# GAT stages of a graph network: edges held channels first in one buffer, leaky relu as a linear part and relus, projection ahead of the segment sum, attention weights broadcast by transfers

### What does this kernel compute?

```python
h = relu(_graph_norm(x, ...))                 # N = 50000 rows of C = 64
xl = (h @ Wl).reshape(N, H, C)                # H = 4 heads
xr = (h @ Wr).reshape(N, H, C)
ee = (ea @ We).reshape(-1, H, C)
f = leaky_relu(xl[src] + xr[dst] + ee, 0.2)
logits = einsum('ehc,hc->eh', f, att)
m = segment_max(logits, dst); a = exp(logits - m[dst])
alpha = a / segment_sum(a, dst)[dst]
out = segment_sum(xl[src] * alpha[:, :, None], dst)
return out.mean(axis=1) + bias                # edges are sorted by dst; each node has a self loop
```

### What does the change do?

The gather now writes into one buffer `HT`, tile after tile, which is turned in place: the relu with the norm's scale and bias is ScalarE's, as it takes the transposes out of PSUM. With leaky(z) = 0.2 z + 0.8 relu(z), the logits become a linear part, computed by matmuls with folded weights (`line` on the edge attributes, `linh` on the channels), and a part from two relus. Edge and self projections have banks of their own, and the edge projection is two matmuls for each half, on the channels and on the attributes, which are padded with zeros to 128 rows. The softmax stores alpha to DRAM. The values stage loads it back, each head's row broadcast to 64 partitions, takes source minus destination with one matmul, multiplies, projects all heads to 64 channels, scans those 64 channels in place, and one small matmul per tile turns back and adds the self term. The loops are written out. Less `starts`, less the rows of the norm's coefficients (`ABrow`).

```diff
-                m["edges"] = w.enter_context(nc.sbuf_tensor(f"edges{b}", [P, TILES, 2 * C], F32))
-                m["alpha"] = w.enter_context(nc.sbuf_tensor(f"alpha{b}", [P, TILES, H], F32))
+                m["HT"] = w.enter_context(nc.sbuf_tensor(f"edge_channels{b}", [P, EP], F32))
...
+        for r, sign in enumerate((1.0, -1.0)):
+            for k in range(2):
+                step(nc.vector.tensor_scalar(m["wdiff"][r * C:(r + 1) * C, k * C:(k + 1) * C],
+                                             ident[r * C:(r + 1) * C, r * C:(r + 1) * C], sign, None, ALU.mult))
...
+            step(nc.vector.tensor_copy(wrow[0:C, :], ident[0:C, 0:C]))
+            step(nc.vector.tensor_copy(wrow[C:P, :], wmean[C:P, C:P]))
+            for n, (of, to) in enumerate(((wl2, w["linh"]), (wes, w["line"]))):
+                step(nc.vector.tensor_tensor(prod[:, n, :], of[:, b, :], m["attrow"][:, b, :], ALU.mult))
+                step(nc.vector.tensor_reduce(to[:, :], prod[:, n, :].rearrange("p (h c) -> p h c", c=C), AX, ALU.add))
+            step(nc.vector.tensor_scalar(w["line"][:, :], w["line"][:, :], SLOPE, None, ALU.mult))
+            step(nc.vector.tensor_scalar(w["linh"][0:C, :], w["linh"][0:C, :], SLOPE, None, ALU.mult))
+            step(nc.vector.tensor_scalar(w["linh"][C:P, :], w["linh"][C:P, :], -SLOPE, None, ALU.mult))
+            step(nc.vector.tensor_scalar(w["att"][:, :, :], w["att"][:, :, :], 1.0 - SLOPE, None, ALU.mult))
...
-                    pool.indirect_dma_start(m["edges"][:, t, side * C:(side + 1) * C], None, table[:, :],
+                    at = t * P + side * C
+                    pool.indirect_dma_start(m["HT"][:, at:at + C], None, table[:, :],
...
 def gat_logits(nc, block, held, a, m, b):
...
+    RING = 4
     with ExitStack() as ctx:
+        EA = [ctx.enter_context(nc.sbuf_tensor(f"{stage}_attributes{k}", [P, CH], F32)) for k in range(RING)]
+        RS = [ctx.enter_context(nc.sbuf_tensor(f"{stage}_self{k}", [P, 2, CH], F32)) for k in range(2)]
+        D = [ctx.enter_context(nc.sbuf_tensor(f"{stage}_apart{k}", [P, 2, CH], F32)) for k in range(2)]
...
+        HT, banks = m["HT"], m["bank"]
+        turn_bank, self_bank, edge_bank, logit_bank = banks[0:2], banks[2:4], banks[4:6], banks[6:8]
+        def chunk(c):
+            return HT[:, c * CH:(c + 1) * CH]
+        @block.sync
+        def _(sp):
+            def load(c):
+                k = c % RING
+                if c >= RING:
+                    sp.wait_ge(ze, 2 * (c - RING) + 2)
+                sp.dma_start(EA[k][0:DE, :], a["ea16T"][:, c * CH:(c + 1) * CH]).then_inc(loaded[k], 16)
+            sp.wait_ge(blank, RING)
+            for c in range(RING - 1):
+                load(c)
+            for c in range(NCH):
+                if c + RING - 1 < NCH:
+                    load(c + RING - 1)
+                sp.wait_ge(kept, c + 1)
+                sp.dma_start(m["logits_row"][:, c * CH:(c + 1) * CH], LR[c % 2][:, :]).then_inc(stored[c % 2], 16)
+            for k in range(2):
+                sp.wait_ge(stored[k], 16 * (NCH // 2))
+        @block.tensor
+        def _(pe):
+            def turn(c):
+                k = c % 2
+                pe.wait_ge(m["landed"][k], GATHERED * (c // 2 + 1))
+                if c >= 2:
+                    pe.wait_ge(hidden, c - 1)
+                for j in range(CT):
+                    t = c * CT + j
+                    last = nc.tensor.transpose(turn_bank[k][:, j * P:(j + 1) * P], HT[:, t * P:(t + 1) * P], m["ident"][:, :])
+                last.then_inc(turned, 1)
+            def project(c):
+                pe.wait_ge(hidden, c + 1)
+                for f in range(2):
+                    if c:
+                        pe.wait_ge(rs, 2 * c + f - 1)
+                    nc.tensor.matmul(self_bank[f][:, :], m["wself"][:, f * P:(f + 1) * P], chunk(c),
+                                     start=True, stop=True).then_inc(zs, 1)
+                pe.wait_ge(loaded[c % RING], 16 * (c // RING + 1))
+                if c >= 2:
+                    pe.wait_ge(kept, c - 1)
+                nc.tensor.matmul(logit_bank[c % 2][0:H, :], m["line"][:, :], EA[c % RING][:, :], start=True, stop=False,
+                                 skip_group_check=True)
+                nc.tensor.matmul(logit_bank[c % 2][0:H, :], m["linh"][:, :], chunk(c), start=False, stop=False,
+                                 skip_group_check=True)
+                for f in range(2):
+                    if c:
+                        pe.wait_ge(apart, 2 * c + f - 1)
+                    nc.tensor.matmul(edge_bank[f][:, :], m["wz"][:, f * P:(f + 1) * P], chunk(c), start=True, stop=False)
+                    nc.tensor.matmul(edge_bank[f][:, :], m["wes"][:, b, f * P:(f + 1) * P], EA[c % RING][:, :],
+                                     start=False, stop=True).then_inc(ze, 1)
+            def logits(c):
+                for f in range(2):
+                    pe.wait_ge(apart, 2 * c + f + 1)
+                    last = nc.tensor.matmul(logit_bank[c % 2][0:H, :], m["att"][:, f, :], D[c % 2][:, f, :],
+                                            start=False, stop=f == 1, skip_group_check=True)
+                last.then_inc(logit, 1)
+            turn(0)
+            for c in range(NCH):
+                if c + 1 < NCH:
+                    turn(c + 1)
+                project(c)
+                if c:
+                    logits(c - 1)
+            logits(NCH - 1)
+        @block.scalar
+        def _(act):
+            def hide(c):
+                act.wait_ge(turned, c + 1)
+                nc.scalar.activation(chunk(c), turn_bank[c % 2][:, :], ACT.Relu, bias=m["AB"][:, 1:2],
+                                     scale=m["AB"][:, 0:1]).then_inc(hidden, 1)
+            def rectify(c):
+                for f in range(2):
+                    act.wait_ge(zs, 2 * c + f + 1)
+                    if c >= 2:
+                        act.wait_ge(apart, 2 * (c - 2) + f + 1)
+                    nc.scalar.activation(RS[c % 2][:, f, :], self_bank[f][:, :], ACT.Relu,
+                                         bias=m["eem"][:, f:f + 1]).then_inc(rs, 1)
+            def keep(c):
+                act.wait_ge(logit, c + 1)
+                if c >= 2:
+                    act.wait_ge(stored[c % 2], 16 * (c // 2))
+                nc.scalar.activation(LR[c % 2][:, :], logit_bank[c % 2][0:H, :], ACT.Identity,
+                                     bias=m["lin0"][:, 0:1]).then_inc(kept, 1)
+            hide(0)
+            for c in range(NCH):
+                if c + 1 < NCH:
+                    hide(c + 1)
+                rectify(c)
+                if c:
+                    keep(c - 1)
+            keep(NCH - 1)
         @block.vector
         def _(dve):
+            for k in range(RING):
+                nc.vector.memset(EA[k][:, :], 0.0).then_inc(blank, 1)
+            for c in range(NCH):
                 for f in range(2):
+                    dve.wait_ge(rs, 2 * c + f + 1)
+                    dve.wait_ge(ze, 2 * c + f + 1)
+                    if c >= 2:
+                        dve.wait_ge(logit, c - 1)
+                    nc.vector.scalar_tensor_tensor(D[c % 2][:, f, :], edge_bank[f][:, :], 0.0, RS[c % 2][:, f, :],
+                                                   ALU.max, ALU.subtract).then_inc(apart, 1)
...
-            act.wait_ge(back, 1)
+            act.wait_ge(done, 1)
             for g in range(RG):
-                nc.scalar.activation(alpha[:, g * RT:(g + 1) * RT, :].rearrange("p t h -> p h t"),
-                                     banks[2 + g][:, 0:H * RT].rearrange("p (h t) -> p h t", h=H), ACT.Copy)
+                act.dma_start(m["alpha_row"][:, g * RT * P:(g + 1) * RT * P].rearrange("h (t p) -> t h p", p=P), L[:, g, :, :]
+                              ).then_inc(written, 16)
+            act.wait_ge(written, 16 * RG)
...
 def gat_values(nc, block, held, m, b):
...
+    RING = 3
     table = m["T"][b + 1]
     with ExitStack() as ctx:
+        def bufs(name, n, *shape, dt=F32):
+            return [ctx.enter_context(nc.sbuf_tensor(f"{stage}_{name}{k}", list(shape), dt)) for k in range(n)]
+        AL = bufs("alpha", RING, P, 2, CH)
+        CB = bufs("goes_on", RING, C, CH, dt=BF16)
+        V = bufs("weighted", 2, P, 2, CH)
+        OE = bufs("out", 2, P, CT, C)
...
+        HT, banks = m["HT"], m["bank"]
+        diff_bank, unit_bank, row_bank = banks[0:2], banks[2:4], banks[4:6]
+        LOADED = 16 * (H + 1)
         @block.sync
         def _(sp):
+            for c in range(NCH):
+                k = c % RING
+                at = slice(c * CH, (c + 1) * CH)
+                if c >= RING:
+                    sp.wait_ge(weighted, c - RING + 1)
+                    sp.wait_ge(summed, c - RING + 1)
+                for h in range(H):
+                    r, f = h % 2, h // 2
+                    sp.dma_start(AL[k][r * C:(r + 1) * C, f, :], m["alpha_row"][h, at].partition_broadcast(C)
```

(183 more changed lines are left out.)

217 lines of the change are left out of this document (18 added, 199 removed).

### What does the profiler show before the change?

The page is one execution under the profiler, slowest core; times in us unless marked ns, Lnnn a source line. Parts: engine busy times, 40 slices in busy tenths (PEclk is TensorE's granted clock), DMA queues, the critical chain, the costliest instruction groups (busy, mean ns, idle before and its releaser), DMA issues. The chain is left out here.

```text
span 2941.8 us, 33186 instructions
## 1 busy us (share of the span) xinstructions
PE 1796.9 (61%) x7392; PEld 1206.3 (41%) x7392; DVE 1849.8 (63%) x2611; ACT 887.1 (30%) x1482; POOL 1770.4 (60%) x1687
## 2 busy tenths in 40 slices
PE   2356995763799746799955599900045543333976
PEld 2256331211799635633311598800011123333655
DVE  8844985547999633499855999949811123332556
ACT  3324774442000002477743000012222221111544
POOL 7677777770577767777771377734567747773000
PEclk8678998886555567899977555555566665556988
DMA  7456111120111185611111011158722220012547
GB/s 248 154 176 226 33 31 29 28 28 8 29 43 45 35 350 197 227 32 32 31 28 14 20 40 45 44 204 340 302 71 55 51 35 25 32 34 91 190 159 269
DMA packets 120369, 296.39 MB, mean 101 GB/s; under 512 B 41152, under 2 KB 67528, under 8 KB 120192
## 3 DMA queue, kind: packets, MB, share of 16 engines
q1 hardware_dynamic: 44252, 129.03, 12.8%
q10 hardware_dynamic: 22964, 107.69, 10.2%
q0 software_dynamic: 53104, 59.19, 8.6%
HBM read 191.47 MB, written 110.13 MB: 103 GB/s over the span
## 5 line engine op out<-in xcount | busy, mean ns | idle before, releaser
L880 POOL DMA_INDIRECT edges<-table_x,gidx x800 | 790.9, 989 | 277.5 <-issue 263.8
L1370 POOL DMA_INDIRECT table_x<-gv_out,sidx x400 | 402.7, 1007 | 328.7 <-DVE gv_out L1332 202.4
L1285 PE MATMUL bank<-wout,gv_summed 128*128 128x64 f32 x1600 | 344.8, 405 | 13.1 <-DVE gv_summed L1324 13.1
L1285 PEld LDWEIGHTS bank<-wout,gv_summed 128*128 128x128 f32 x1600 | 327.8, 312 | 39.8 <-issue 37.4
L1112 PE MATMUL bank<-gl_z_edge,att 128*4 128x512 f32 x400 | 220.5, 688 | 133.7 <-DVE gl_z_edge L962 132.6
L1421 PE MATMUL bank<-ident,eh_gathered 128*128 128x128 f32 x200 | 47.8, 383 | 356.8 <-DMA eh_gathered<-table_h,gidx 356.8
L1370 POOL DMA_INDIRECT table_mean<-em_out,sidx x200 | 200.2, 1001 | 87.8 <-issue 62.0
L1324 DVE TENSOR_TENSOR_SCAN gv_summed<-gv_goes_on,gv_summed,bank 128x512 f32<-128x512 bf16 x200 | 244.6, 1265 | 0.0
L1396 POOL DMA_INDIRECT eh_gathered<-table_h,gidx x200 | 188.8, 944 | 70.1 <-issue 62.4
L1275 PE MATMUL bank<-ident,gv_weighted 128*128 128x128 f32 x800 | 185.8, 411 | 21.5 <-DVE gv_weighted L1315 21.5
L1541 PE MATMUL bank<-w2a,em_summed 65*128 65x65 f32 x400 | 91.8, 421 | 173.5 <-DVE em_summed L1515 173.5
(11 more groups left out here) (201 smaller groups left out, 3784.5 us busy)
## 6 DMA issues: line engine op xcount, KB each, us to landing
h_sum<-in_x SPq DMA_DIRECT2D x26, 960.0 KB, 6.3
gb_rows<-table_x ACTq DMA_DIRECT2D x26, 960.0 KB
table_x<-gb_next ACTq DMA_DIRECT2D x26, 960.0 KB, 8.5
h_more<-table_x SPq DMA_DIRECT2D x26, 960.0 KB, 8.7
edges<-table_x,gidx POOLq DMA_INDIRECT x800
gv_goes_on<-cont_row SPq DMA_DIRECT2D x100, 128.0 KB, 3.0
table_x<-h_out ACTq DMA_DIRECT2D x13, 960.0 KB, 3.8
ts_rows<-table_x ACTq DMA_DIRECT2D x13, 960.0 KB, 8.0
```

Of the source, the lines that this page charges most:

```text
L880: pool.indirect_dma_start(m["edges"][:, t, side * C:(side + 1) * C], None, table[:, :], bass.IndirectOffsetOnAxis(ap=m["gidx"][:, t, side: ...
L1285: last = nc.tensor.matmul(banks[4 + k][:, j * C:(j + 1) * C], Y[k][:, f, j * P:(j + 1) * P], m["wout"][:, f, :], start=f == 0, stop=f == 1)
L1370: pool.indirect_dma_start(table[:, :], bass.IndirectOffsetOnAxis(ap=m["sidx"][:, t:t + 1], axis=0), OE[k][:, j, :], None, bounds_check=N - ...
```

### What were the times without the change?

| | |
|---|---|
| median of 3 | 2945.13 us (2940.56 to 2950.41) |
| profiled execution, its time and its span | 2943.47 us, 2941.8 us |
| PE busy | 1796.9 us (61%) |
| DVE busy | 1849.8 us (63%) |
| ACT busy | 887.1 us (30%) |
| POOL busy | 1770.4 us (60%) |
| mean granted TensorE clock | 0.708 of full speed |

### Faster or slower?

New time over old: 1.0629, so slower.

The changed kernel takes 3129.96 us, the median of four executions (3128.73 to 3133.74), against 2945.2 us for the kernel before: a ratio of 1.0629, 95% interval 1.0609 to 1.0649, or 185 us more. The profiled execution took 3130.04 us.

A forecast was written before the change was run, and what follows sets the result against it. The prediction took PE, at ten matmuls a chunk, to bound the logits stages: 2945 + 47 (first block's logits) + 99 (second block's) + 9 (both values stages) = 3100 us, range 3050 to 3185.

The forecast's parts named there:

- PE bound from end to end: Logits stages: fifty chunks on PE take 452 us, more than the rest of the gather, so PE sets the whole stage.
- The chunk was forecast at 9.05 us: Logits stages: ten matmuls of 512 columns, 8.6 us, with four transposes of 0.11, about 9.05 us; before, six matmuls.
- +146 had been forecast: Logits stages of both blocks: end at 742 in place of 695 us, +47, and 1695 in place of about 1596, +99.
- the values stage and the way of alpha through DRAM: Values stages: fill, alpha's way through DRAM and a low PE clock together cost +9 us for both blocks.
- The reason for expecting little gain: Values stage: GpSimd is full too, 182 scatters in 240 us with only issue time between, so lighter VectorE gains little.
- The low PE clock that was feared there: Values stages: a low PE clock would cost time, counted within the +9 us for both blocks, with no separate size.
- the backlog: First block's logits: gathered edges waiting at 283 us, worked off by about 400 with PE and VectorE full, before waiting for GpSimd.
- The gain that the lighter VectorE could have given: Matmul under 0.6 us: logits 25 us earlier in each block, 10 us from each values stage, 2875 us; faster: chance 0.05.

### Why was the prediction right in its mechanism, and where its size was off?

The main cause of the 185 us is the number of matmuls in the logits stages. The split of the leaky relu into a linear part and relus, and edge projections of their own banks, gave PE ten matmuls with 512 columns a chunk in place of six, and the stage went from the gather's pace to PE's: 9.55 us a chunk with PE busy 20.00 of 20 us, against 10.1 us for the eight gathers of a chunk, which had begun some 150 us earlier. With the leaky relu alone put back whole, two matmuls fewer, the kernel took 2931.96 us, 0.9953 of before (0.9937 to 0.997). With one matmul more a chunk it took 3216.32 us, and each chunk 0.86 us more. With six matmuls and the change's light VectorE work (the linear part and the edges' attributes left out) it took 2875.19 us, less than before the change. The count of matmuls is not the only thing that can set the stage, though: with six matmuls and the leaky relus on VectorE again it took 2942.78 us, since the gather itself then became slower (1144 in place of 944 ns for one instruction).

Point by point:

- The stage was forecast as PE bound from end to end. That held: no idle time in a chunk, and the softmax starts 126 us behind the first block's last gather.
- The chunk was forecast at 9.05 us, ten matmuls of 0.86 and four transposes of 0.11; it took 9.55. This term was mis-sized. The 0.86 came from two matmuls of one kind in a row; in the chunk the ten took 9.06 us. The 0.46 us more came at four steps between matmuls with 128 output columns and matmuls with 4, about 0.09 us each, and in the first edge matmul, 0.10 us (the last section has the rows). Times 100 chunks, 0.5 us is 50 us, and the logits stages came out at +193 us where +146 had been forecast (both with the stages' earlier or later starts counted in).
- For the values stage and the way of alpha through DRAM, +9 us had been forecast for both blocks; the stretches from softmax to the last scatter came out 5.6 and 3.5 us shorter, so this term was mis-sized too. From the softmax's load to the first scatter it took 63.6 us in the first block against 63.1 before, so the softmax with alpha's way through DRAM took only 0.5 us more, and a scatter took 1.29 in place of 1.32 us. That the sum came within 30 us of the measured time is in part luck: the logits were 47 us too low in it and the values stages 18 us too high. The reason for expecting little gain held: GpSimd's scatters fill the stage. With half of them left out in the changed kernel, a values stage fell from 272 to 214 us and the time to 3012.03 us.
- The low PE clock that was feared there did not come. The clock rose, as the last section shows.
- What carried the forecast was reading the logits stage by its two parts: the backlog, in which PE was already full before the change, and the rest, in which the gather was the limit. VectorE's share of the span fell from 63% to 38%, and none of it came back as time, because in both stages another engine (PE, GpSimd) was already as full.
- The gain that the lighter VectorE could have given stood behind the matmuls: the gather ended 16 us earlier in the first block, with PE far behind it.

The Trainium skill (FP8 and Floating Point Precision, TensorE Precision Notes) says that a true float32 matmul is four passes through the array; by that page four times 512 columns at 2.4 GHz are, as an estimate, 0.85 us. The trace agrees: 0.86 us in a row of one kind.

### What carries over to other kernels?

Rewriting an elementwise step as a sum of linear parts and relus moves work from VectorE to PE, at the price of whole matmuls: count 512-column passes a chunk ahead and after, against the stage's slowest engine, and take the matmul's price from a mix like the new one, not from a run of equal ones. A matmul with 4 output columns cost as much as one with 128 (592 ns a record on `line` and `att`, and on `wes`), and in the kernel before one on 80 rows as much as one on 128 (593 ns on `wedge`); so the 16 attributes, padded with zeros to 128 rows, are paid as whole matmuls. Work saved on an engine pays only if no other engine is as full in that stage.

### What did the runs show of the hardware that was not expected?

A step between matmuls of different widths cost time on PE here. In a chunk of the changed kernel, the four steps between 128 and 4 output columns (self projection to `line`, `linh` to `wz`, `wes` to `att`, `att` to the transposes) each took about 0.09 us more, and the first `wz` matmul 0.10 us more. Steps between matmuls of one width (`line` to `linh`, `wes` to `wz`) took nothing more. With the leaky relu put back whole, `wz` follows the self projection directly. Rows of that kernel's matmuls and weight loads (PEld), from one chunk:

```profile
383.82 1.88 PE L959 MATMUL bank<-edge_channels,wself 128*128 128x512 f32 x4
...
385.12 0.19 PEld L965 LDWEIGHTS bank<-edge_channels,wz 128*128 128x128 f32 x1 [0.24 <-issue]
385.54 1.02 PE L965 MATMUL bank<-edge_channels,wz 128*128 128x512 f32 x2
...
388.12 1.02 PE L966 MATMUL bank<-gl_attributes,wes 128*128 128x512 f32 x2
...
389.07 0.09 PEld L974 LDWEIGHTS bank<-gl_apart,att 128*4 128x4 f32 x2 [0.76 <-issue]
389.07 1.88 PE L974 MATMUL bank<-gl_apart,att 128*4 128x512 f32 x4
```

The step to `wz` is free: the two self projections take 1.72 us from start to start (1.81 us ahead of `line` in the changed kernel), and the weights of `wz` are loaded 0.42 us before its matmul starts, under the matmul ahead of it. The step to `att` costs: `wes` takes 0.95 us from start to start, and the weights of `att` are loaded only as its matmul starts. So that chunk was 2.00 us shorter than the changed kernel's: two matmuls of 0.86 us, and 0.28 us for two steps and the slower `wz`. That the width alone decides this was not tried.

VectorE can slow GpSimd's gathers. Two kernels with six matmuls a chunk in the logits (the linear part and the edges' attributes left out) had the same PE time and the same ScalarE time from 300 to 440 us and differed in VectorE's work. With the leaky relus as eight VectorE passes a chunk, a gather's instruction took 1144 ns (VectorE busy 128.5 of 140 us) and the whole kernel 2942.78 us; with the change's two passes it took 944 ns (33.2 us) and the kernel 2875.19 us. It is not a matter of VectorE's busy time alone, as the gather's group and the busy time of the same stretch show, first of the kernel before, then of the changed kernel with the leaky relu put back and eight matmuls a chunk:

```profile
L880 POOL DMA_INDIRECT edges<-table_x,gidx x106 | 106.6, 1005 | 33.9 <-issue 33.9
...
300.00:440.00 140.00, 136.34 (x376) 49.76 (x376) 132.24 (x230) 106.80 (x206) 106.08 (x106) 1.00 0.15 31
```

```profile
L887 POOL DMA_INDIRECT edge_channels<-table_x,gidx x110 | 105.3, 957 | 35.8 <-issue 35.8
...
300.00:440.00 140.00, 140.00 (x373) 53.40 (x373) 98.62 (x148) 52.02 (x76) 104.51 (x110) 1.00 0.15 32
```

In the kernel before VectorE was busier than beside the gather of 1144 ns, and the gather took 1005 ns; with eight matmuls the same eight passes ran every 7.55 us, and it took 957 ns. What in the passes or their rhythm decides was not tried. The Trainium skill (SBUF — State Buffer, Who interferes with whom) says that a VectorE instruction with two SBUF inputs contends with a GpSimd instruction that reads SBUF, and that a GpSimd-issued transfer can starve for its descriptors. The kernel with the 1144 ns had six passes of that kind a chunk, the one with the 944 ns none, but the trace does not bear this out as the whole reason: in the kernel before all 230 passes of the stretch were of that kind, against 145 of 193 beside the 1144 ns, and its gather was slowed less. The same section of the Trainium skill infers that `tensor_tensor` takes only the shared ports' read side, while making descriptors needs their write side; no run here tests that.

The granted PE clock depended on what PE did rather than on how full it looked. Busy time by stretch in the values stage, first of the kernel before, then of after:

```profile
780.00:980.00 200.00, 195.06 (x915) 184.06 (x915) 194.14 (x230) 0.00 (x0) 151.59 (x151) 0.53 0.17 43
```

```profile
850.00:1050.00 200.00, 155.12 (x545) 65.75 (x543) 104.14 (x115) 0.00 (x0) 151.66 (x155) 0.97 0.45 133
```

Before, with matmuls and transposes of 64 and 128 columns and nearly as much weight loading as matmul time, PE was busy 195 of 200 us at a granted clock of 0.53, mostly the lower of its two levels (1.2 GHz). After, mostly with 512-column matmuls, it was busy 155 of 200 us at 0.97, nearly always the upper one (2.4 GHz). It brought no time here, since GpSimd was the limit.
